# Second attention: the products for the row maxima on 64 rows of the array each, in pairs

## The edit

The M product of head n reads only the 64 rows of its own head, in `qst` and in `kst`: rows 0 to 63 for even n, rows 64 to 127 for odd n. In a unit's list of events the four M products, which stood one by one between the QK products, now stand as two pairs: two ahead of the first QK, two ahead of AV. The first three units' M products, in a list of their own, keep their places. Nothing else changes; the zero halves of `qst` are still there and the QK products still read all 128 rows.

```diff
--- before.py
+++ after.py
@@ -62,25 +62,20 @@
 SM_ALL = SM_MHALF + 1
 
 
-def maxima_chunk(u):
-
-    return [[("M", u, 0)], [("M", u, 1)], [("S", u + 1, 0), ("M", u, 2)], [("M", u, 3), ("R", u - 1, 0)]]
-
-
 def attention_step(u):
 
 
-    m = maxima_chunk(u + LEAD)
-    order = m[0] + [("QK", u, 0)] + m[1] + [("QK", u, 1)] + m[2] + [("O", u - 2, 0), ("QK", u, 2)] + FILL_MID.get(u, [])
-    order += [("AV", u - 1, 0)]
-    order += m[3][:1] + [("T", i, k) for i in range(T) for k in range(KF) if u == QUADS * i + 2 * k + 3]
-    order += m[3][1:] + [("QK", u, 3)] + FILL.get(u, [])
-    if u + LEAD >= UNITS:
-        order = [("QK", u, 0), ("QK", u, 1), ("O", u - 2, 0)] + FILL_MID.get(u, []) + [("AV", u - 1, 0)] + m[3][1:]
+    v = u + LEAD
+    order = [("M", v, 0), ("M", v, 1), ("QK", u, 0), ("QK", u, 1), ("S", v + 1, 0), ("O", u - 2, 0), ("QK", u, 2)]
+    order += FILL_MID.get(u, [])
+    order += [("M", v, 2), ("M", v, 3), ("AV", u - 1, 0)]
+    order += [("T", i, k) for i in range(T) for k in range(KF) if u == QUADS * i + 2 * k + 3]
+    order += [("R", v - 1, 0), ("QK", u, 3)] + FILL.get(u, [])
+    if v >= UNITS:
+        order = [("QK", u, 0), ("QK", u, 1), ("O", u - 2, 0)] + FILL_MID.get(u, []) + [("AV", u - 1, 0), ("R", v - 1, 0)]
         order += [("T", i, k) for i in range(T) for k in range(KF) if u == QUADS * i + 2 * k + 3]
         order += [("QK", u, 2), ("QK", u, 3)] + FILL.get(u, [])
     return [e for e in order if e[0] in FILL_KINDS or 0 <= e[1] < UNITS]
-
 
 
 FILL_KINDS = ("T", "OP", "OA", "X4T", "X4R", "X3R", "FF", "QP", "KC", "LM", "LN", "TA", "TS", "TW", "LV", "AZ", "HOT")
@@ -582,7 +577,8 @@
                         wait_read(pe, "S", u)
                         wait_read(pe, "KT", 2 * q)
                         wait_read(pe, "KT", 2 * q + 1)
-                    pe.matmul(wait_bank(pe, "M", (u, n)), qst[:, u % RING, n // 2, n % 2, :], kst[:, 2 * q + n // 2, :],
+                    rows = slice(64 * (n % 2), 64 * (n % 2) + 64)
+                    pe.matmul(wait_bank(pe, "M", (u, n)), qst[rows, u % RING, n // 2, n % 2, :], kst[rows, 2 * q + n // 2, :],
                               start=True, stop=True).then_inc(filled("M", (u, n)), 1)
                 elif kind == "R":
                     pe.wait_ge(nm_lo, u + 1)
```

## What the kernel has to compute

```python
x = x + L0_xattn(layernorm(x), ctx)          # 1 head, 128 wide
x = x + L0_ffn(layernorm(x))                 # 512 -> 2048 -> 512, times a router weight
# second attention: 32 heads of 16, 512 queries and 512 keys a batch
q = rope((layernorm(x) @ Wq).reshape(b, n, 32, 16))
k, v = split(ctx @ Wkv); k = rope(k)
logits = einsum('bqhd,bkhd->bhqk', q, k) * 16 ** -0.5
attn = einsum('bhqk,bkhd->bqhd', softmax(logits), v)
x = x + attn @ Wout + bout
x = x + layernorm(x) @ ternary(weight).T + bias
```

## Baseline

| | us |
|---|---|
| time, median of 3 runs (lowest to highest) | 208.72 (207.77 to 210.35) |
| profiled execution, slowest core (6) | 215.5, mean granted TensorE clock 0.807 |
| profiled execution, median of cores 0 to 3 | 205.2, mean granted TensorE clock 0.934 |
| TensorE busy, core 6 | 189.0 (88%) |
| VectorE busy, core 6 | 150.3 (70%) |
| ScalarE busy, core 6 | 116.8 (54%) |
| GpSimd busy, core 6 | 116.6 (54%) |

### Profiler output for the unedited kernel

The page is one execution under the profiler, slowest core; times in us unless marked ns, Lnnn a source line. Parts: engine busy times, 40 slices in busy tenths (PEclk is TensorE's granted clock), DMA queues, the critical chain, the costliest instruction groups (busy, mean ns, idle before and its releaser), DMA issues.

```text
span 215.5 us, 3861 instructions; the slowest of 8 cores (204.6 to 215.5 us)
## 1 busy us (share of the span) xinstructions
PE 189.0 (88%) x1386; PEld 156.5 (73%) x1386; DVE 150.3 (70%) x241; ACT 116.8 (54%) x232; POOL 116.6 (54%) x183
## 2 busy tenths in 40 slices
PE   8689339999937999399999979999999999999784
PEld 5468138879936898299887766887878888768573
DVE  2789994679999998942242798678777787743362
ACT  3257316145875029223723787878777787767400
POOL 3335950189999999993042877566654740003020
PEclk9789856888875888757888888888888888888999
DMA  5999100097441050310005300000000000000002
GB/s 135 297 307 344 53 0 3 9 298 278 158 155 79 2 195 0 134 64 0 0 0 198 97 0 1 4 1 4 2 5 2 4 1 4 1 4 5 0 0 97
DMA packets 4210, 15.85 MB, mean 74 GB/s; under 512 B 480, under 2 KB 1248, under 8 KB 2784
## 3 DMA queue, kind: packets, MB, share of 16 engines
q1 hardware_dynamic: 4192, 15.62, 21.9%
HBM read 15.02 MB, written 0.52 MB: 72 GB/s over the span
## 4 chain that ended last, share of the span: by engine, by line
PE 55%; POOL 22%; DVE 12%; ACT 5%; DMA 2%; issue 2%; SPq 0%; POOLq 0%; ACTq 0%; DVEq 0%
PE banks L382 20%; PE banks L618 9%; PE banks L607 9%; PE banks L585 9%; POOL kstg L1109 5%; POOL rbuf L1091 5%; POOL kr L1099 4%; DVE att L910 4%; POOL kr L1096 3%; DMA wqk<-in_wqk 2%; POOL kstg L1107 2%; POOL kstg L1106 2%; PE banks L441 2%; PE banks L500 2%; PE banks L591 1%
## 5 line engine op out<-in xcount | busy, mean ns | idle before, releaser
L1008 DVE TENSOR_REDUCE nmx<-banks 128x1 f32<-128x512 f32 x64 | 42.4, 688 | 15.1 <-PE banks L585 14.7
L804 ACT ACTIVATE wt<-banks 128x512 f32<-128x512 f32 x64 | 36.6, 597 | 5.1 <-PE banks L607 4.1
L607 PE MATMUL banks<-qst,kst 128*128 128x256 f32 x128 | 30.6, 332 | 0.5 <-ACT wt L804 0.4
L585 PE MATMUL banks<-kst,qst 128*128 128x512 f32 x64 | 30.6, 489 | 0.0
L607 PEld LDWEIGHTS banks<-qst,kst 128*128 128x128 f32 x128 | 23.7, 218 | 5.3 <-ACT wt L804 2.7
L1065 POOL TENSOR_TENSOR rstd<-veps,small_sb 128x1 f32<-128x1 f32 x8 | 4.4, 553 | 33.5 <-DVE veps L870 33.5
L382 PE MATMUL banks<-x2h,w1h 128*128 128x256 f32 x64 | 20.5, 320 | 0.0
L618 PE MATMUL banks<-wt,va 128*17 128x128 f32 x512 | 19.7, 303 | 0.5 <-ACT wt L804 0.5
L382 PE MATMUL banks<-x2l,w1h 128*128 128x256 f32 x64 | 20.1, 315 | 0.0
L382 PE MATMUL banks<-x2h,w1l 128*128 128x256 f32 x64 | 20.1, 315 | 0.0
L382 PE MATMUL banks<-w2h,gh 128*128 128x512 f32 x32 | 15.0, 468 | 4.7 <-ACT w2h L699 4.7
(11 more groups left out here) (181 smaller groups left out, 477.0 us busy)
## 6 DMA issues: line engine op xcount, KB each, us to landing
w1r<-in_w SPq DMA_DIRECT2D x4, 1024.0 KB, 12.5
w2r<-in_w SPq DMA_DIRECT2D x4, 1024.0 KB, 8.3
wkv<-in_wkv SPq DMA_DIRECT2D x2, 512.0 KB, 7.4
w1r<-in_l_wq SPq DMA_DIRECT2D x1, 1024.0 KB, 5.2
w2r<-in_l_wout SPq DMA_DIRECT2D x1, 1024.0 KB, 4.9
w2r<-in_l_wt SPq DMA_DIRECT2D x1, 1024.0 KB, 4.9
ct<-in_ctx SPq DMA_DIRECT2D x2, 256.0 KB, 4.2
x<-in_x SPq DMA_DIRECT2D x1, 512.0 KB, 6.9
```

Source lines behind the costliest of these rows:

```text
L585: pe.matmul(wait_bank(pe, "M", (u, n)), qst[:, u % RING, n // 2, n % 2, :], kst[:, 2 * q + n // 2, :], start=True, stop=True).then_inc(fil ...
L607: mm = pe.matmul(bank[number % SCORE_BANKS][:, pr * 2 * P:(pr + 1) * 2 * P], kst[:, 2 * q + pr, cols(n)], qst[:, u % RING, pr].rearrange(" ...
L804: act.activation(wt[:, number % WT_RING, :], bank[number % SCORE_BANKS], ACT.Exp, scale=float(HD) ** -0.5).then_inc(exp_done, 1)
L1008: dve.tensor_reduce(nmx[:, u, n:n + 1], group(dve, "M", (u, n)), AX.X, ALU.max, negate=True).then_inc(emptied("M", (u, n)), 1)
```

## On the chip

The kernel now needs 6.3% more time.

| | before | after |
|---|---|---|
| time, median (lowest to highest), us | 209.53 (207.77 to 211.41), 4 runs | 220.82 (220.52 to 221.59), 4 runs |
| ratio, 95% interval | 1 | 1.063 (1.058 to 1.069) |
| core 0 of the profiled execution, span in us, mean granted clock | 204.6, 0.933 | 216.8, 0.895 |

A forecast was written before the change was run, and what follows sets the result against it. TensorE was taken to set the pace of the steady second attention, down to VectorE's floor. From 208.7 us, +1.4 for pairs and switches, +0.5 for early products and +0.4 for bank waits gave 211.0 us, range 204.5 to 214.5.

The forecast's parts named there:

- The early products, taken at 0.5 us: Before the steady part: 12 maxima products pay switches without a partner, 3.5 us at most, partly in TensorE idle time; +0.5 us.
- The switches of the steady units: Steady second attention: array-shape switches cost +0.47 us a unit against -0.36 from pairs; net +0.11, over 13 units +1.4 us.
- each second weight load: Pairs of the steady units: about 0.05 us, an estimate, taken off the 0.23 us that each pair hides.
- The wait that the order brings: Steady units: two pairs share two banks, VectorE's reduction delays the second pair's last product about 0.3 us in some; +0.4 us.
- The strongest way to slower: Second attention: every switch costs 0.2 us or more, early products lie on the path; 214.4 us; over 2% slower given 0.32.

## Looking back

### Why the prediction was wrong

**The main cause was absent from it: TensorE's clock.** The fall of the granted clock is the largest part of the loss, at least 5.1 of the 12.2 us that core 0 lost, and the prediction had no term for it. The prediction worked out every term at the clock of the kernel before, 1.00. Measured, the granted clock fell to 0.50 on all eight cores in the opening of the second attention, near 123 us on core 0, and stayed there for 7 to 20 us. Before the fall, TensorE had mostly 64-row products and gaps for 5 us. With only the 12 maxima products ahead of the steady part put back on 128 rows, the time over the kernel before went from 6.3% to 1.9%. With ten full-row products added in the same stage and nothing taken away, the clock stayed at 1.00 on six cores, and the kernel was 3.1% over the one before instead of 6.3%. On core 0 the way from the first maxima product to the first attention-value product takes 23.6 us at the low clock and 19.3 us at the full one with the added products in it, so the low clock costs at least 4.3 us there and 0.8 in the next unit; without the 2.3 us that the added products take themselves it would be some 7.4 us of that core's 12.2 (an estimate, and the upper end, as a part of them fills gaps). In a run that gave the opening twelve small 64-row products ahead of full ones, the clock stayed 1.00 on all cores and the kernel took 1.5% more: the switches alone do not let the clock fall. That it is the half rows by themselves is not shown as firmly, as these small products also took away some of TensorE's idle time (1.3 us in that stage instead of 2.0). The Trainium skill, "TensorE: Matmul & The Clock Gate", Part 1, says that the clock gate follows how busy TensorE has been recently. The traces show its two levels, 0.50 and 1.00, and that the busy share of the profile is no measure of what lets it fall: 3.77 of 5 us around the fall, against 3.65 before, where the clock held.

**The early products, taken at 0.5 us: the step that failed at any clock.** The prediction bounded the 12 early products at 12 x 0.29 = 3.5 us and took 0.5, as TensorE idles there in part. Both figures are too small. A way into the 64-row shape and out again costs 0.40 us at full clock (a full product with a small 64-row one ahead of it takes 0.63 us instead of 0.23), up to 4.8 us for twelve. And idle time absorbs less than half of it: with such switches twelve times, the clock at 1.00 on all cores, that stage took 17.8 us instead of 14.8, 3.0 us more. With 64 rows in this stage alone, on the old order, the low clock comes on top: 2.4% or 4.6 us, and 4.2 to 5.9 us in that stage. The prediction counted the idle time only as a cushion; where ten full-row products stood in it, the clock held on six cores of eight.

**The switches of the steady units: right mechanism, a size that came out by luck.** Forecast: +0.11 us a unit, for 0.36 us gained by the pairs and 0.47 lost to switches. Measured: with the order alone ten units took 42.7 us, with the 64-row pairs as well 44.0, +0.13 us a unit. The pairs do overlap (two products span 0.50 us, as long as one), which hides 2 x 0.23 = 0.46 us a unit; the 0.05 us that the prediction took off for each second weight load stands in no row, and the products of a pair start within 0.01 us of each other. The switches then cost 0.46 + 0.13 = 0.59 us (worked out from these): 0.09 each way in instead of 0.18, but 0.20 out instead of 0.11, and two prices that the prediction did not have: 0.11 more for the score products behind the first pair, and 0.11 more into the attention-value product, which starts 0.20 us late behind a 64-row pair and 0.09 behind full products. Gain and price were both some 0.1 us too small, and their difference was right. The Trainium skill, "TensorE: Matmul & The Clock Gate", Why this matters for your kernels, has the concurrency of products in distinct row groups, and its "TensorEngine Tiling (Array Packing)", Key Properties, the drain at a change of mode; the traces agree with both.

**The wait that the order brings: wrong partner, too small.** The prediction feared that VectorE would hold the second pair's bank, 0.4 us in all. The order alone, with all products on 128 rows, cost 1.3%, 2.8 us: 0.9 in the opening and 0.16 us a steady unit. In the steady units it is ScalarE, not VectorE: the first two score products now stand side by side, and the third waits for the exponential that frees its bank (1.5 us of such waits in ten units before, 3.0 after the reordering, against 1.6 us lost). What the order costs in the opening was not taken apart.

**The sum.** Forecast 211.0 us, in a range of 204.5 to 214.5; measured 220.8. The strongest way to slower, 214.4 us, had larger switches and 2.6 us for the early products, for which it gave no working, and no clock either. From the runs, in points of the time before: the order 1.3, the 64-row pairs in the steady part 0.6 (half a point of uncertainty on each), the 64-row products of the opening 4.4. Of these 4.4 points the clock is the larger part: on core 0, 23.6 us fell to 16.3 with full rows there, 7.3 us, of which at least 4.3 are the clock, so at most 3.0 the switches.

What stays open: whether 64-row products in pairs, had the opening been ordered so, would have kept the clock. With only the steady pairs in place the clock still fell for a while on three cores of eight, between 130 and 140 us, so pairs are not safe in a stage with gaps. How the 4.4 points divide between clock and switches is bounded only, by the 4.3 us that the clock took at least. And whether the half rows or the gaps that they leave weigh more for the clock was not parted.

### What to carry to other kernels

Splitting the array by rows hides the second product of a pair, 0.23 us for 512 columns, but one way in and out of the shape costs 0.4 us; so a single pair loses, and it wants more pairs behind each other in one shape (by these figures two would about pay, an estimate that no run tested). Before narrowing the rows of products in a stage where TensorE already has gaps, read PEclk there: the low clock cost 5 to 7 us of core 0's 12 here, and the busy share then looked better, not worse (5.00 of 5 us). And an order that puts two users of two banks side by side moves the wait to the third.

### What the runs showed of the hardware

- A 512-column product over 64 of 128 rows is as long as one over all rows (0.50 us against 0.50 behind a switch), but the clock fell with it: with lone 64-row products the granted clock fell to 0.50 on eight cores of eight, with the same number of full ones in the same places on none of cores 0 to 3 before, even though half of the full ones' stationary rows hold zeros.
- Going into a 64-row shape and out again between full products costs 0.40 us at full clock, even for 16 columns (0.63 us instead of 0.23).
- Once low, the clock came back at 131 to 137 us where full-row products followed; where 64-row pairs followed, it came back near 130 us on two cores and on the other six was low at 142 us or later, though TensorE's busy share was 4.95 to 5.00 of 5 us in the low stretch.
- Even with all rows in use, one core of eight dropped to 0.66 in 120 to 125 us with the new order: full rows did not keep the clock up on every core.
